# Block-wise router and scatters, with three blocks' norm inside the attention's last steps

**Profiler page.** One profiled execution on the slowest core, in us unless ns is written; L12 is line 12 of the kernel. 1 busy time (PEld: TensorE's weight loads), 2 busy tenths in 40 slices (PEclk: granted clock), 3 DMA queues, 4 the chain that ended last, 5 costly groups with the idle time before them and its releaser, 6 DMA issues.

```text
span 1177.4 us, 21184 instructions
## 1 busy us (share of the span) xinstructions
PE 1035.6 (88%) x8404; PEld 562.0 (48%) x8404; DVE 824.6 (70%) x1185; ACT 798.5 (68%) x1533; POOL 153.5 (13%) x200
## 2 busy tenths in 40 slices
PE   4875899979889999999999999999999969649993
PEld 3643688843323333333333333333333337638883
DVE  3757633326769999999999999999995043424553
ACT  2564533346579999999999999999999944105561
POOL 1002000016330000000000000000000000632443
PEclk9696999988979999999999999999999996659997
DMA  7000000000000000000000000000000000133764
GB/s 275 1 1 0 1 1 0 1 1 0 1 1 2 2 29 30 29 30 2 30 30 30 1 30 29 30 27 5 2 2 2 1 1 1 47 99 95 192 194 149
DMA packets 24001, 41.23 MB, mean 35 GB/s; under 512 B 6460, under 2 KB 13759, under 8 KB 23520
## 3 DMA queue, kind: packets, MB, share of 16 engines
q1 hardware_dynamic: 21120, 32.86, 8.9%
q0 software_dynamic: 2496, 4.27, 1.0%
q10 hardware_dynamic: 288, 2.76, 0.6%
HBM read 25.39 MB, written 15.15 MB: 34 GB/s over the span
## 4 chain that ended last, share of the span: by engine, by line
DVE 43%; PE 20%; another core or an unknown queue 3%; issue 2%; ACT 2%; DMA 1%; SPq 0%; POOLq 0%; POOL 0%; DVEq 0%
DVE mx L1489 40%; PE ps L1051 4%; PE ps L1023 3%; PE ps L1225 3%; PE ps L905 2%; PE ps L907 1%; PE ps L906 1%; PE ps L1198 1%; PE ps L1001 1%; PE ps L992 1%; PE ps L1143 1%; PE ps L1174 1%; DMA yin<-yk 1%; DMA b<-moe_in 0%
## 5 line engine op out<-in xcount | busy, mean ns | idle before, releaser
L1489 DVE TENSOR_REDUCE mx<-ps 128x2 f32<-128x1024 f32 x512 | 586.2, 1214 | 44.7 <-PE ps L992 44.7
L687 ACT ACTIVATE probs<-ps 128x512 f32<-128x512 f32 x1024 | 540.4, 598 | 46.3 <-PE ps L1051 37.4
L1051 PE MATMUL ps<-Qb,Ks 32*128 32x512 f32 x1024 | 328.3, 498 | 1.7 <-ACT probs L687 1.6
L1023 PE MATMUL ps<-probs,V 128*16 128x256 f32 x4096 | 320.6, 386 | 7.1 <-ACT U L681 7.1
L992 PE MATMUL ps<-Ks,Qb 32*128 32x512 f32 x1024 | 257.5, 502 | 5.0 <-ACT Qb L693 4.5
L1051 PEld LDWEIGHTS ps<-Qb,Ks 32*128 32x128 f32 x1024 | 150.1, 183 | 214.7 <-issue 122.6
L1023 PEld LDWEIGHTS ps<-probs,V 128*16 128x16 f32 x4096 | 67.2, 94 | 134.2 <-issue 77.6
L992 PEld LDWEIGHTS ps<-Ks,Qb 32*128 32x128 f32 x1024 | 95.9, 184 | 42.4 <-DVE mx L1489 25.3
L448 POOL TENSOR_SCALAR mhi<-mn 128x16 fp32r<-128x16 f32 x16 | 4.1, 254 | 440.7 <-DVE mn L1497 409.0
L768 ACT ACTIVATE eh<-ps,b 128x256 f32<-128x256 f32 x92 | 36.0, 477 | 31.9 <-PE ps L907 31.9
L504 POOL DMA_INDIRECT yk<-ye,target x46 | 45.7, 993 | 73.9 <-DVE ye L1681 63.0
(11 more groups left out here) (281 smaller groups left out, 1304.9 us busy)
## 6 DMA issues: line engine op xcount, KB each, us to landing
w<-moe_in SPq DMA_DIRECT2D x46, 256.0 KB
buf<-zeros SPq DMA_DIRECT2D x11, 792.0 KB, 3.4
gz<-buf SPq DMA_DIRECT2D x23, 132.0 KB
FW<-ffn_in SPq DMA_DIRECT2D x1, 2824.5 KB, 12.3
yin<-yk SPq DMA_DIRECT2D x4, 512.0 KB
SW<-spectral_in ACTq DMA_DIRECT2D x1, 1479.5 KB, 9.8
DW<-mods_in ACTq DMA_DIRECT2D x1, 1219.0 KB, 6.4
x<-x_in SPq DMA_DIRECT2D x4, 256.0 KB, 10.8
```

The lines of the kernel that those rows point to most:

```text
L687: act.activation(probs[:, 4 * (s % 4) + g, :], score(n), ACT.Exp, scale=SCALE1) \
L1023: last = pe.matmul(ps[32 * g:32 * g + VW, 6, queries], V[:, kt, col:col + VW], probs[:, 4 * (s % 4) + g, queries], start=(kt == 0 and half ...
L1051: pe.matmul(score(n), Ks[rows, hg, kt * P:kt * P + P], Qb[rows, hg, :], start=True, stop=True).then_inc(sem.st_ready, 1)
L1489: dve.tensor_reduce(mx[:, k // 16 % 2, k % 16 // 4, k % 4, 2 * pair:2 * pair + 2], ps[:, at:at + 2, :], AX, ALU.max).then_inc(sem.bank_rea ...
```

**Timings so far.**

| | us |
|---|---|
| median of the runs | 1174.61 |
| the profiled execution's own time | 1179.19 |
| its span | 1177.4 |
| TensorE (PE) busy | 1035.6 (88%) |
| VectorE (DVE) busy | 824.6 (70%) |
| ScalarE (ACT) busy | 798.5 (68%) |
| GpSimd (POOL) busy | 153.5 (13%) |

**Computes.**

```python
h = _layernorm(x) * (1 + ca) + sa
x = x + ga * _L1_attn_ref(h, ...)      # 16 heads of width 8, softmax over all 2048 keys;
                                       # the result is out @ fc_w.T + fc_b + h
h = _layernorm(x) * (1 + cb) + sb
# _L1_ffn_ref(h): eight experts, two per token
score = relu(h @ rw1 + rb1) @ rw2 + rb2
_, topi = top_k(score, 2)
gate = softmax(where(mask, score, -inf))
for e in range(8):
    y = relu(h @ W1[e] + b1[e]) @ W2[e] + b2[e]
    out = out + gate[:, e:e + 1] * y
x = x + gb * out
```

**Change tried.** The head transposes, the projection, the residual and the norm of blocks 0 to 2 are moved into steps 236 to 255 of the attention (`ahead` on TensorE), beside 14 more calls of `keep_warm`; ScalarE takes a square root at step 246. The projection's gain and the unprojected part of the residual are prepared by GpSimd near the attention's beginning. Block 3 follows the attention. The router runs block by block with another order of its products. The gates are taken once for all blocks, behind the table of tiles, and no longer go with the rows: both results of a token are scaled at the end. The copies of the rows move from GpSimd to VectorE. Each tile's two weight matrices arrive in one transfer, three of them ahead of the end of the scatters, five buffers deep; the tiles' biases are selected on VectorE. 16 unread products stand where there were 30. The core of the diff:

```diff
+            def expert_weights(i):
+                e = sp.value_load(expert[0:1, i:i + 1], min_val=0, max_val=EXP - 1)
+                if i > 4:
+                    sp.wait_ge(sem.ey_ready, i - 4)
+                sp.dma_start(w[:, i % 5, :, :], experts[:, :, bass.ds(e * FF, FF)]).then_inc(w_in[i % 5], 16)
+
+            def rows_in(i):
+                r = sp.value_load(place[0:1, i:i + 1], min_val=0, max_val=8 * EXP)
+                if i > 4:
+                    sp.wait_ge(sem.scaled, i - 4)
+                sp.dma_start(gz[:, i % 5, :, :], pairs[bass.ds(r * P, P), :, :]).then_inc(read_in[i % 5], 16)
+
+            for i in range(3):
+                expert_weights(i)
             sp.wait_ge(sem.sent, 16 * 2 * NT)
             for i in range(TILES):
-                e = sp.value_load(expert[0:1, i:i + 1], min_val=0, max_val=EXP - 1)
-                r = sp.value_load(place[0:1, i:i + 1], min_val=0, max_val=8 * EXP)
-                if i > 3:
-                    sp.wait_ge(sem.scaled, 2 * (i - 3))
-                sp.dma_start(gz[:, i % 4, :, :], pairs[bass.ds(r * P, P), :, :]).then_inc(read_in[i % 4], 16)
-                if i > 2:
-                    sp.wait_ge(sem.w1_lo, i - 2)
-                    sp.wait_ge(sem.eh_copied, 4 * (i - 2))
-                sp.dma_start(w1[:, i % 3, :], moe_in[:, bass.ds(e * FF + w1_at, FF)]).then_inc(up_in[i % 3], 16)
-                sp.dma_start(b1[:, i % 3, :], moe_in[:, bass.ds(e * FB + b1_at, FB)]).then_inc(up_in[i % 3], 16)
-                if i > 2:
-                    sp.wait_ge(sem.ey_ready, i - 2)
-                sp.dma_start(w2[:, i % 3, :], moe_in[:, bass.ds(e * FF + w2_at, FF)]).then_inc(w2_in[i % 3], 16)
+                rows_in(i)
+                if i < 2:
+                    expert_weights(i + 3)
+                elif i > 4:
+                    expert_weights(i)
...
+            pool.wait_ge(sem.bcast_copied, 2)
+            pool.tensor_tensor(fcg[:, :], aw["fc"], gb[:, 2, :], ALU.mult).then_inc(sem.gains_made, 1)
+            pool.wait_ge(sem.ln_z, 17 * 3)
+            pool.wait_ge(sem.zT_ready, TB * 2)
+            for b in range(TB):
+                part_z, xt = z[:, 4 * b:4 * b + 4, :], x[:, 4 * b:4 * b + 4, :]
+                pool.tensor_tensor(part_z, part_z, wide(gb[:, 3, :], [P, 4, P], 1), ALU.mult).then_inc(sem.z_scaled, 1)
+                pool.tensor_tensor(xt, xt, wide(gb[:, 4, :], [P, 4, P], 1), ALU.add).then_inc(sem.z_scaled, 1)
+                pool.wait_ge(sem.z_scaled, 2 * b + 2)
+                pool.tensor_tensor(xt, xt, part_z, ALU.add).then_inc(sem.x_biased, 1)
...
+            pool.wait_ge(sem.moe_in, 48)
+            pool.tensor_copy(rw1_[0][:, :], mw["rw1"]).then_inc(sem.weight_split, 1)
+            pool.wait_ge(sem.weight_split, 3)
+            pool.tensor_tensor(rw1_[1][:, :], mw["rw1"], rw1_[0][:, :].bitcast(F32), ALU.subtract).then_inc(sem.weight_split, 1)
+
             for b in range(TB):
-                pool.wait_ge(sem.ln_z, 17 * 3 + 1 + 4 * (b + 1))
-                pool.tensor_copy(zx[:, 4 * b:4 * b + 4, 1, 0:P], zx[:, 4 * b:4 * b + 4, 0, 0:P]).then_inc(sem.row_twin, 1)
+                pool.wait_ge(sem.hT_ready, TB * 2 + b + 1)
+                pool.wait_ge(sem.hT_first, TB + b + 1)
+                block = slice(512 * b, 512 * b + 512)
+                pool.tensor_tensor(hT1[1][:, block], hT[:, block], hT1[0][:, block].bitcast(F32), ALU.subtract) \
+                    .then_inc(sem.hT_second, 1)
             pool.wait_ge(sem.row_made, 4)
-            pool.wait_ge(sem.row_twin, TB)
             pool.wait_ge(sem.buf_zero, 16 * 11)
-
             for b in range(TB):
+                pool.wait_ge(sem.row_twin, b + 1)
                 pool.wait_ge(sem.slot_ready, b + 1)
...
+            def norm_std(first, last, n):
+                act.wait_ge(sem.ln_var, n)
+                act.activation(sd[:, first:last], ve[:, first:last], ACT.Sqrt).then_inc(sem.ln_std, 1)
...
+                    if s == 246 and g == 0:
+                        norm_std(0, 12, 4)
...
+            def modulated(b):
+                act.wait_ge(sem.zT_ready, TB * 2 + b + 1)
+                block = slice(512 * b, 512 * b + 512)
+                act.activation(hT1[0][:, block], bank(z_bank[b]), ACT.Identity, bias=modv[:, 9:10], scale=cv[:, 3:4]) \
+                   .then_inc(sem.hT_first, 1)
+                act.activation(hT[:, block], bank(z_bank[b]), ACT.Identity, bias=modv[:, 9:10], scale=cv[:, 3:4]) \
+                   .then_inc(sem.hT_ready, 1)
+
+            def relu(tb, fb):
+                if tb > 1 and fb == 0:
                     act.wait_ge(sem.sc_ready, tb - 1)
+                act.wait_ge(sem.rh_ready, 4 * tb + fb + 1)
+                act.activation(rh[:, tb % 2, fb, :], bank(rh_bank[fb]), ACT.Relu, bias=mw["rb1"][:, fb:fb + 1]) \
+                   .then_inc(sem.rh_copied, 1)
+
+            relu(0, 0)
+            relu(0, 1)
+            relu(0, 2)
+            relu(0, 3)
+            norm_std(12, 16, 5)
+            modulated(3)
+            for tb in range(1, TB):
                 for fb in range(FB):
-                    act.wait_ge(sem.rh_ready, 4 * tb + fb + 1)
-                    act.activation(rh[:, tb % 2, fb, :], up_bank(fb), ACT.Relu, bias=mw["rb1"][:, fb:fb + 1]) \
-                       .then_inc(sem.rh_copied, 1)
-
-            def gate_exps(tb):
-                act.wait_ge(sem.gate_step, 5 * tb + 1)
-                act.activation(gate[:, cols(tb, 4), :], sc[:, cols(tb, 4), :], ACT.Exp).then_inc(sem.gate_exp, 1)
...
+            act.wait_ge(sem.gate_step, 6)
+            for b in range(TB):
+                act.wait_ge(read_in[b], 16 * (tiles_read[b] + 1))
+                for t in range(4 * b, 4 * b + 4):
+                    act.activation(yin[:, 1, t, :], yin[:, 1, t, :], ACT.Identity, scale=gate2[:, t, 1:2]).then_inc(sem.y_scaled, 1)
...
+            def heads(b):
+
+                if 0 < b < 3:
+                    pe.wait_ge(sem.oT_copied, b)
+                elif b == 3:
+                    pe.wait_ge(sem.bank_read, reads[-1])
+                for i in range(4):
+                    last = pe.transpose(ps[:, first_turn, i * P:i * P + P], z[:, 4 * b + i, :], ident)
+                last.then_inc(sem.oT_ready, 1)
+
+            def fc(b):
+
+                pe.wait_ge(sem.oT_copied, b + 1)
+                pe.wait_ge(sem.gains_made, 1)
+                if b == 0:
+                    pe.wait_ge(sem.rows_read, 16)
+                elif b < 3:
+                    pe.wait_ge(sem.aux_ready, b)
+                for i in range(4):
+                    last = pe.matmul(ps[:, last_turn, i * P:i * P + P], OnT[:, b % 2, i * P:i * P + P], fcg[:, :],
+                                     start=True, stop=True)
+                last.then_inc(sem.fc_ready, 1)
+
+            def turn_z(b):
+
+                pe.wait_ge(sem.ln_z, 17 * 3 + 4 * (b + 1) + (1 if b < 3 else 2))
+                if b == 0:
+                    pe.wait_ge(sem.bank_read, reads[turn_at["turn", 15]])
+                elif b == 1:
+                    pe.wait_ge(sem.aux_ready, 3)
+                elif b == 2:
+                    pe.wait_ge(sem.hT_ready, TB * 2 + 1)
+                for i in range(4):
+                    last = pe.transpose(ps[:, z_bank[b], i * P:i * P + P], zx[:, 4 * b + i, 0, 0:P], ident)
+                last.then_inc(sem.zT_ready, 1)
+
+            def ahead(n):
+
+                if n in (0, 3, 6):
+                    heads(n // 3)
+                elif n in (8, 11, 15):
+                    fc((n - 8) // 3)
+                elif n == 13:
+                    pe.wait_ge(sem.oT_copied, 3)
+                elif n in (22, 23):
+                    for _ in range(7):
+                        keep_warm()
+                elif n in (28, 31, 34):
+                    turn_z((n - 28) // 3)
+                keep_warm()
+
...
-                    keep_warm()
+                    ahead(2 * (s - 236))
...
+                    ahead(2 * (s - 236) + 1)
...
+            router(0)
+            pe.wait_ge(sem.hT_ready, TB * 2 + 3)
+            heads(3)
+            fc(3)
+            router(1)
+            turn_z(3)
+            router_scores(0)
+            router(2)
+            places(0)
+            router_scores(1)
+            router(3)
+            places(1)
+            router_scores(2)
+            places(2)
+            router_scores(3)
+            places(3)
+            for b in range(TB):
+                last = pe.matmul(ps[:, 0, 0:EXP], cw["ones"], part[:, b, :], start=(b == 0), stop=(b == TB - 1))
+            last.then_inc(sem.count_ready, 1)
...
+                if tb == 0:
+                    pe.wait_ge(sem.gate_step, 5)
+                    pe.wait_ge(sem.moe_consts, 2)
+                    pe.wait_ge(sem.placed, TB)
+                    pe.wait_ge(sem.tab_step, 1)
+                    pe.wait_ge(sem.rh_copied, 4 * TB)
...
-            for _ in range(30):
+            for _ in range(16):
```

(186 more changed lines are left out.)

216 lines of the change are left out of this document (74 added, 142 removed).

**Outcome.** Change in run time: +0.7%.

The kernel takes 1182.69 us (median of 11 runs, 1179.57 to 1192.23) against 1175.04 us before (1173.91 to 1179.77, 11 runs): the ratio is 1.007, interval 1.0046 to 1.0094. It is slower, by 7.7 us (0.7%; the interval leaves out 1), where 32 us less were forecast. The profiled execution took 1191.15 us (span 1189.3 us), so it is one of the longer ones.

What follows compares the result with a forecast made beforehand. The prediction saw one chain behind the attention (projection, norm, router, scatters) as the bound. Minus 31, 4 and 3 us, plus about 5 and 2 us, made minus 31 us: 1143 us, range 1130 to 1158.

Steps and rivals of the forecast that it cites:

- ScalarE's square root with its two table switches, and the inserted products: In the attention's last steps: the root's table switches and inserted products lengthen the attention by about 5 us.
- VectorE's idle time as the room: Attention's last twenty steps: three blocks' projection and norm go into VectorE's idle time, 31.4 us before the last reciprocal.
- strongest way to the other side: Attention: insertions waiting for VectorE hold back scores and exponentials, stalls until scatters land remain; 1178 us, chance of slower 0.04.
- keep the 43.6 us: Row scatters on GpSimd, 1000.4 to 1043.9: pace stays, not compressible below 41 us, they can only start earlier.
- 31 were forecast for the first scatter: Router to first scatter: 21 us counted from the reciprocal at 947.9, instead of 52 us, minus 31 us.
- The bias sums and the fewer unread products: Between scatters and first expert rows: 16 unread products instead of 30, minus 4 us; bias sums earlier, minus 3 us.
- scaling at the end: At the kernel's very end: scaling by the gates adds about 2 us.
- The expert tiles: Expert loop behind the scatters: keeps its pace, no gain or loss booked.

**Why the prediction was wrong: the clock was not in the sum.**

**The main cause.** The attention's last stage, from VectorE's last maximum to the last exponential, grew from 46.5 to 82.4 us, and most of this is a halved TensorE clock. The change sets a square root into the attention's step 246. ScalarE switches its table twice for it (1.28 us each), TensorE stands idle for 2.2 us, and its granted clock falls from 1.00 to 0.50 (2.4 to 1.2 GHz) and stays there for about 50 us, to the end of the attention. That cost 19.4 us by the medians: with the same unread products moved from just behind the gap into it, the clock stayed at 1.00 and the kernel took 1163.3 us instead of 1182.7. With the table switches taken away (a copy in the root's place) the clock stayed at 1.00 too, and the kernel took 1164.7 us. The square root and its switches alone, put into the kernel before without anything else of the change, made it 1192.7 us instead of 1175.7, at a clock of 0.50. So without the fall of the clock the change gained 11.7 us; with it, it lost 7.7 us.

**The step that failed.** The prediction booked "ScalarE's square root with its two table switches, and the inserted products" as about 5 us more of attention; it was 35.9 us (82.4 against 46.5). It took the switches as ScalarE's time alone, didn't ask what TensorE does meanwhile, and put the clock at nothing. Yet the table before had shown lower granted clocks in the stretches where TensorE has idle time: 0.80, 0.67 and 0.50 behind the attention. The page "ScalarE: Activation LUTs" of the Trainium skill, section "What ACT_TABLE_LOAD costs", gives 1283 ns for a table load, and the trace agrees (1.28 us); it was not the switches' own duration that was mis-sized.

**The inserted work was mis-sized as well.** With the clock at 1.00, the stage from VectorE's last maximum to the last exponential took 59.8 us, where it was 46.5 us before: 13.3 us, not 5. TensorE had been busy for 52.5 of 53 us in those steps, so there was no idle time to take the transposes, the projections (1.16 us for each block) and the norm's transposes, nor the 28 added unread products (30 of them took 3.9 us). The prediction had this number before it and still went by VectorE's idle time as the room. Its strongest way to the other side was near to this: insertions that wait for VectorE were to hold back the scores. But with the products in the gap TensorE was busy for 60.7 of 61 us, so it is the inserted work that cost time and hardly its waits; it is a matter of 8 us beyond the forecast, and not what made the kernel slower. A part of the 52.5 us had been unread products, and the change kept all of them; whether the inserted work could have stood in their place, no run shows.

**The scatters did not keep their pace.** The prediction let the scatters keep the 43.6 us that they took before. They took 55.2 us, and with the products in the gap 54.1 us, GpSimd waiting 10.5 us for the last block's places. VectorE's long waits for an unknown releaser had been there before, 7.8 us in the router and 15.1 us at the bias adds; now one of them (15.9 us, and 13.0 us with the products in the gap) stands ahead of the last block's choice, on the scatters' path. It is not there in every execution: without the square root, and with the added products left out, the longest was 5.2 us, and the scatters took 48.4 us. So some 5 us are the router's own pace, and 6 to 7 us this wait, where it occurs. With the scatters held back until all places were known, the places came 4.7 us earlier than with the products in the gap alone, and the waits stood where the scatters ran. What VectorE waits for in them stays open.

**What was right.** From the last exponential to the first scatter it was 55.3 us before and is 27.3 us now, 28 us less; 31 were forecast for the first scatter. The bias sums and the fewer unread products gave 5.3 us of the 7 us expected, and scaling at the end cost 1.6 us where 2 were expected. The expert tiles, forecast to keep their pace, took 3.2 us less. The gain in front of the scatters was made nearly as forecast, and then lost: 22.6 us to the clock in the profiled executions (82.4 against 59.8 us), 8 us more than allowed to the inserted work, 5 to 12 us to the scatters.

**What to carry to other kernels.**

Before a table switch or any other pause is put on one engine, ask which engine runs dry in it, and if it is TensorE, give it work for that time: the same unread products saved 19 us in the gap, and behind it no saving was seen (1182.7 us with them, 1181.3 us without). Where the chain of waits is to be shortened by moving work under another stage, look at the idle time of every engine that the work needs there, and not only at the one that is idle. A small pause is to be priced by what it does to the clock behind it, for as long as the work behind it does not bring the clock back.

**What the runs showed of the hardware.**

The granted clock depended on what had come before, and not only on the work at hand. The attention's last steps ran at 1.00 for all of 893 to 946 us before; with nothing added but the square root they ran at 0.50 from 930 to 960 us, behind a 2.2 us gap. In the kernel after it is 0.50 for 47 us behind such a gap, with TensorE busy throughout:

```profile
933.00:980.00 47.00, 46.99 (x261) 17.76 (x265) 7.10 (x15) 21.08 (x39) 4.15 (x3) 0.50 0.00 1
```

So steps that ran at the full clock before did not raise it again once it had fallen. In one run it came back while 14 unread products of 128 rows ran back to back, for 5.2 us; it had not with 28 products of 32 rows, spread among the scores. Which of these differences counts is not shown. It came back as well when the last value products ran alone at the attention's end (0.92 granted from 960 to 963 us in the kernel before with the gap).
